# Routing logits taken from the first normalised rows, and from eight more columns of w_out

## The edit

`x` gets eight more columns for each token. They hold the first layernorm's rows times `gate`, times the standard deviation of the token. `w_out` and the bias get eight more columns too: `w_out` (and `b_out`) times `gate` with its column means taken off. The residual, on 136 columns for 128, then leaves in the eight columns the logits up to a positive factor, and the top two are taken from there; the gap of the two is multiplied by `rs3` later. `turn2` and its copy are gone; ScalarE copies the turned first rows instead, and the gate product reads that copy, with as many matmuls as before. The product with `w_out` goes into two banks and adds its bias with two matmuls for one. The split of the bias into three bf16 parts moves from VectorE to GpSimd. The opening is in another order, with 2 filler matmuls for 12, batch 0 is placed before batch 1's residual, and batch 3 leaves the opening before its product with `w_out`, while its gate product is in the opening. The slots of the steps in the tile loop are set by how many slots ahead each runs. A send now waits for `xn2` too.

```diff
+FIRST_IN_SLOTS = 3
+
+WIDE = D + E
+RANK_AT, TOTAL_AT, EARLY_AT = G * E, 2 * G * E, 2 * G * E + E
 
 GROUPS = ((0, 2), (2, 4), (4, 6), (6, 7), (7, 8))
 SD_GROUPS = ((0, 2), (2, 4), (4, 6), (6, 7), (7, 8))
...
+        def p_turned(b):
+
+            return {0: bank[3], 1: bank[4], 2: bank[0]}.get(b, bank[6])
+
+        def p_hidden(b):
+
+            return {1: bank[4], 2: bank[0]}.get(b, bank[6])
+
+        def p_halves(b):
+
+            return (bank[4], bank[5]) if b in (1, 2) else (bank[6], bank[7])
+
+        def p_attn(b, j):
+
+            half = p_halves(b)[j // (G // 2)]
+            return half[:, j % (G // 2) * WIDE:(j % (G // 2) + 1) * WIDE]
+
+        def p_choice(b):
+
+            return {0: bank[1], 1: bank[2]}.get(b, bank[3])
+
+        def p_xg(b):
+            at = EARLY_AT + E if b == FIRST_IN_SLOTS else 0
+            return p_choice(b)[:, at:at + G * E]
+
+        def p_rank(b):
+            return p_choice(b)[:, RANK_AT:TOTAL_AT]
+
+        def p_total(b):
+            return p_choice(b)[:, TOTAL_AT:EARLY_AT]
+
+        def p_early(b):
+            return p_choice(b)[:, EARLY_AT:EARLY_AT + E]
 
...
+        def batch_at(t, ahead):
+
+            b, odd = divmod(t + ahead, STEP)
+            return b + 1 if odd == 0 and FIRST_IN_SLOTS <= b + 1 < B else None
...
+            def split_bias():
+                pool.wait_ge(s_const, 1)
+                pool.wait_ge(s_bias_in, 16)
+                pool.wait_ge(s_fold, 1)
+                pool.tensor_copy(b_part[0][:], b_rows[:]).then_inc(s_split, 1)
...
+                    wait_apart(pool, a["xn2"], b + 1)
                     wait_apart(pool, a["place"], b + 1)
...
-            def turned(b):
-                act.wait_ge(a["xn2T_ps"], b + 1)
-                act.activation(xn2T[b % 2], p_second(b)[:], ACT.Copy).then_inc(a["xn2T"], 1)
-
...
+            def keep_turned(b):
+                act.wait_ge(a["xn1T_ps"], b + 1)
+                if b == 0:
+                    act.wait_ge(a["mixed"], 1)
+                wait(act, a["xg_ps"], b - 1)
+                act.activation(xn1T[b % 2], p_turned(b)[:], ACT.Copy).then_inc(a["xn1T"], 1)
+
...
+                dve.scalar_tensor_tensor(out=gate_c[:], in0=p_fold[:, 0:E], scalar=-1.0 / D,
+                                         in1=gate[:], op0=ALU.mult,
+                                         op1=ALU.add).then_inc(s_gate_c, 1)
+
+            def fold_gate():
+                dve.wait_ge(s_fold_ps, 1)
+                dve.tensor_copy(w_out_wide[:, D:WIDE], p_fold[:, E:2 * E])
+                dve.tensor_copy(b_rows[:, D:WIDE],
+                                p_fold[0:BIAS_ROWS, 2 * E:3 * E]).then_inc(s_fold, 1)
 
...
             def residual(b):
 
 
                 inverse(2, b, ROOT2, sd2, rs2)
+                dve.wait_ge(a["xg"], b + 1)
                 for j in range(G):
                     last = dve.scalar_tensor_tensor(
-                        out=x_tile(b, j), in0=p_first(b)[:, j * D:(j + 1) * D],
-                        scalar=rs2[b % 2][:, j:j + 1], in1=x_tile(b, j), op0=ALU.mult,
-                        op1=ALU.add)
+                        out=x_wide(b, j), in0=p_attn(b, j), scalar=rs2[b % 2][:, j:j + 1],
+                        in1=x_wide(b, j), op0=ALU.mult, op1=ALU.add)
                 last.then_inc(a["x1"], 1)
                 minus_mean_over_sd(nm2[:, b * G:(b + 1) * G], b, mv2, rs2).then_inc(a["nm2"], 1)
 
...
+            def gate_of_x(b):
+                roots = sd1[b][:] if b < REST else rest_root[
+                    :, (b - REST) * G:(b - REST + 1) * G]
+                dve.wait_ge(a["xg_ps"], 4 if b == 2 else b + 1)
+                if b == REST:
+                    dve.wait_ge(rest["root"], 1)
+                dve.tensor_tensor(x[:, b * G:(b + 1) * G, D:WIDE],
+                                  p_xg(b).rearrange("p (j e) -> p j e", j=G),
+                                  roots[:, :, None].broadcast_to([P, G, E]),
+                                  ALU.mult).then_inc(a["xg"], 1)
 
             def top(b):
                 n = b % 2
-                wait_apart(dve, a["gate_ps"], b + 1)
+                wait_apart(dve, a["x1"], b + 1)
                 for j in range(G):
-                    last = dve.max(top8[n][:, j, :], logits(b)[:, j, :])
+                    last = dve.max(top8[n][:, j, :], x_wide(b, j)[:, D:WIDE])
                 last.then_inc(a["top8"], 1)
+
+            def choice(b):
+                n = b % 2
                 wait_apart(dve, a["top8"], b + 1)
                 for j in range(G):
                     last = dve.max_index(choice8[n][:, j, :], top8[n][:, j, :],
-                                         logits(b)[:, j, :])
+                                         x_wide(b, j)[:, D:WIDE])
                 last.then_inc(a["choice"], 1)
-                dve.tensor_tensor(row[b % ROWS][:, :, D + 2], top8[n][:, :, 1],
-                                  top8[n][:, :, 0], ALU.subtract)
+                dve.tensor_tensor(gap[n][:], top8[n][:, :, 1], top8[n][:, :, 0],
+                                  ALU.subtract).then_inc(a["gap"], 1)
 
...
+            def a_slot(t, part):
+                to_mix, to_scan, to_sums2, to_residual, to_top, to_choose, to_put = (
+                    batch_at(t, ahead) for ahead in (17, 16, 14, 12, 11, 10, 9))
+                if part == 0:
+                    if to_sums2 is not None:
+                        start2(to_sums2)
+                    if to_residual is not None:
+                        residual(to_residual)
+                    if to_top is not None:
+                        top(to_top)
+                    if to_choose is not None:
+                        offset3(to_choose)
+                        choose(to_choose)
+                    if to_mix is not None:
+                        mix_rows(to_mix)
+                    if to_put is not None:
+                        tags(to_put)
+                        put(to_put)
+                    if to_mix is not None:
+                        gate_of_x(to_mix)
                 else:
-                    if has1:
-                        mean_var(2, b1, mv2, stats2)
-                    if has2:
-                        put(b2)
+                    if to_scan is not None:
+                        scan(to_scan)
+                    if to_residual is not None:
+                        start3(to_residual)
+                    if to_top is not None:
+                        choice(to_top)
 
...
-            constants()
             start1(1)
+            weights()
+            offset1(1)
+            fold_gate()
             mix_rows(0)
-            offset1(1)
+            start1(2)
+            start1(3)
+            offset1(2)
             scan(0)
-            start1(2)
             mix_rows(1)
-            offset1(2)
+            offset1(3)
+            start1(4)
+            gate_of_x(0)
             start2(0)
             residual(0)
             start3(0)
+            top(0)
+            offset3(0)
+            choice(0)
+            choose(0)
+            tags(0)
+            put(0)
             scan(1)
-            offset3(0)
             mix_rows(2)
+            start1(5)
+            gate_of_x(1)
             start2(1)
+            offset1(4)
             residual(1)
-            top(0)
-            choose(0)
-            sums3(1)
-            put(0)
-            mean_var(3, 1, mv3, stats3)
+            offset1(5)
+            start3(1)
+            top(1)
+            offset3(1)
+            choice(1)
+            choose(1)
+            tags(1)
+            put(1)
             scan(2)
-            offset3(1)
-            start1(3)
-            start1(4)
-            start2(2)
-            offset1(3)
-            residual(2)
-            top(1)
-            choose(1)
-            sums3(2)
-            put(1)
-            mean_var(3, 2, mv3, stats3)
-            offset1(4)
-            mix_rows(3)
-            offset3(2)
-            start1(5)
             table_start(0)
             table_end(0)
             use_tiles(0)
-            scan(3)
-            top(2)
-            choose(2)
-            start2(3)
-            put(2)
+            gate_of_x(2)
+            start2(2)
+            residual(2)
+            mix_rows(3)
+            start3(2)
             chunk_of(0)
             fetch_w1(0)
-            offset1(5)
+            top(2)
+            offset3(2)
+            choice(2)
+            choose(2)
+            tags(2)
 
...
+                pe.matmul(p_fold[:, 0:E], ones_f[:], gate[:], start=True,
+                          stop=True).then_inc(s_gate_sum, 1)
+
+            def fold_gate():
+                pe.wait_ge(s_gate_c, 1)
+                pe.matmul(p_fold[:, E:2 * E], w_out[:], gate_c[:], start=True, stop=True)
+                pe.matmul(p_fold[0:BIAS_ROWS, 2 * E:3 * E], b_cols[:], gate_c[:], start=True,
+                          stop=True).then_inc(s_fold_ps, 1)
 
...
             def times_w_out(b):
                 if b == 0:
```

(120 more changed lines are left out.)

400 lines of the change are left out of this document (193 added, 207 removed).

## What the kernel has to compute

```python
x = x + layernorm(attn(layernorm(x)))
x = x + layernorm(ffn(layernorm(x)))

# attn: a recurrence along the tokens of a batch
inp = mix * x + (1.0 - mix) * shifted
h = relu(einsum('bsd,ed->bse', inp, W_in) + b_in)
state = state * decay + h_t          # scan over the tokens
return einsum('bsd,ed->bse', states, W_out) + b_out

# ffn: top 2 of 8 experts for each token
gate_logits = einsum('bsd,de->bse', inputs, gate_kernel)
weights, selected_experts = top_k(gate_logits, 2)
weights = softmax(weights)
layer_1 = gmm(sorted_hidden, w0); layer_2 = gmm(sorted_hidden, w1)
layer_3 = gmm(silu(layer_1) * layer_2, wo)
out = sum over the two experts of layer_3 * weight
```

## Baseline

| | before |
|---|---|
| time, median of 3 runs | 296.56 us (296.32 to 296.8) |
| the profiled execution, its time | 297.26 us |
| its span in the profile | 295.5 us |
| PE (matmul) busy | 255.1 us, 86% |
| DVE busy | 209.1 us, 71% |
| ACT busy | 174.2 us, 59% |
| POOL busy | 166.1 us, 56% |
| PE busy in 0:20, 20:30, 30:40, 40:50, 50:60 us | 9.79, 6.25, 6.98, 7.25, 8.72 us |
| granted TensorE clock there | 1.00, 0.62, 0.50, 0.84, 0.51 |
| PE busy in 120:160 us, clock | 39.42 us, 1.00 |
| PE busy in 281:296 us | 0 us |

### One profiled run, no edit

How to read it: one execution, slowest core, us unless ns; L and a number is a source line. 1 busy time by engine, 2 the same in 40 slices (tenths; PEclk the granted TensorE clock), 3 DMA queues, 4 the chain that set the end, 5 groups by cost and what they waited for, 6 DMA issues and landing times.

```text
span 295.5 us, 8069 instructions
## 1 busy us (share of the span) xinstructions
PE 255.1 (86%) x2056; PEld 236.9 (80%) x2056; DVE 209.1 (71%) x939; ACT 174.2 (59%) x439; POOL 166.1 (56%) x187
## 2 busy tenths in 40 slices
PE   0767686899998999999999999899999999999900
PEld 0336344699998999999999999899999999999900
DVE  3786999788795687658756866687664343798775
ACT  3634358466656566765684485465655655658581
POOL 8000377784178757874776687577633333258740
PEclk9995568599999999999999999999999999999985
DMA  5999811313211122112212311342332214702047
GB/s 128 162 381 325 240 56 57 86 43 74 68 42 33 46 77 72 47 57 77 63 43 68 79 43 57 92 111 84 92 85 75 69 37 156 314 21 81 20 142 213
DMA packets 28139, 29.65 MB, mean 100 GB/s; under 512 B 4570, under 2 KB 21180, under 8 KB 28096
## 3 DMA queue, kind: packets, MB, share of 16 engines
q1 hardware_dynamic: 22832, 20.04, 24.1%
q0 software_dynamic: 4544, 8.97, 9.5%
q10 hardware_dynamic: 720, 0.13, 0.3%
HBM read 17.53 MB, written 12.05 MB: 100 GB/s over the span
## 4 chain that ended last, share of the span: by engine, by line
PE 62%; POOL 11%; DVE 10%; issue 8%; DMA 4%; ACT 3%; DVEq 1%; POOLq 0%; SPq 0%; ACTq 0%
PE bank L1597 34%; PE bank L1634 17%; POOL expert_rows L434 7%; PE bank L1592 2%; PE bank L1532 2%; PE bank L1548 2%; POOL pair_rows L447 2%; PE bank L1520 2%; DMA sb_x<-in_L_attn_x 1%; PE bank L1541 1%; DMA pair_rows<-sb_y_rows,sb_y_pair 1%; ACT sb_early L519 1%; PE bank L1512 1%; DVE sb_early L827 1%; DMA expert_rows<-sb_row,sb_place 1%
## 5 line engine op out<-in xcount | busy, mean ns | idle before, releaser
L1597 PE MATMUL bank<-sb_xeT,sb_w_now 128*128 128x128 f32 x1136 | 141.2, 278 | 1.2 <-DVE sb_gated L1220 1.2
L1597 PEld LDWEIGHTS bank<-sb_xeT,sb_w_now 128*128 128x128 f32 x1136 | 134.8, 195 | 3.0 <-issue 3.0
L447 POOL DMA_INDIRECT pair_rows<-sb_y_rows,sb_y_pair x71 | 72.9, 1027 | 55.4 <-ACT sb_y_rows L619 37.0
L434 POOL DMA_INDIRECT expert_rows<-sb_row,sb_place x64 | 65.4, 1022 | 47.3 <-DVE sb_place L934 28.4
L1220 DVE TENSOR_TENSOR sb_gated<-bank,sb_silu 128x512 f32<-128x512 f32 x71 | 49.0, 690 | 52.4 <-PE bank L1597 47.6
L1634 PE MATMUL bank<-sb_w_raw,sb_gated 128*128 x568 | 76.1, 277 | 2.7 <-issue 2.7
L1634 PEld LDWEIGHTS bank<-sb_w_raw,sb_gated 128*128 128x128 f32 x568 | 69.1, 192 | 3.6 <-issue 3.4
L585 ACT ACTIVATE sb_xeT<-bank 128x128 f32<-128x128 f32 x71 | 19.7, 277 | 64.0 <-PE bank L1592 63.9
L590 ACT ACTIVATE sb_silu<-bank 128x512 f32<-128x512 f32 x71 | 42.5, 598 | 20.1 <-PE bank L1597 19.9
L608 ACT ACTIVATE sb_w_now<-sb_w_raw 128x512 f32 x71 | 44.4, 626 | 0.4 <-issue 0.4
L1239 DVE COPY sb_w_now<-sb_w_raw 128x512 f32 x71 | 31.6, 445 | 1.5 <-issue 1.5
(11 more groups left out here) (179 smaller groups left out, 266.2 us busy)
## 6 DMA issues: line engine op xcount, KB each, us to landing
sb_taken_rows<-expert_rows SPq DMA_DIRECT2D x71, 65.5 KB, 1.9
sb_w_raw<-in_L_ffn_w SPq DMA_DIRECT2D x2, 2048.0 KB, 15.6
sb_pairs_early<-pair_rows SPq DMA_DIRECT2D x3, 1024.0 KB, 7.7
out_dram<-sb_x SPq DMA_DIRECT2D x3, 512.0 KB, 3.8
pair_rows<-sb_y_rows,sb_y_pair POOLq DMA_INDIRECT x71, 2.4
sb_x<-in_L_attn_x SPq DMA_DIRECT2D x4, 256.0 KB, 6.8
expert_rows<-sb_row,sb_place POOLq DMA_INDIRECT x64, 2.5
expert_rows<-sb_pad_row SPq DMA_DIRECT2D x8, 65.5 KB, 2.0
```

The costliest lines, as they stand in the source:

```text
L434: pool.indirect_dma_start(expert_rows[:, :], bass.IndirectOffsetOnAxis(ap=place[b % ROWS][:, k, j:j + 1], axis=0), row[b % ROWS][:, j, :], ...
L447: pool.indirect_dma_start(pair_rows[:, :], bass.IndirectOffsetOnAxis(ap=y_pair[group % 2][:, t % PAIRS:t % PAIRS + 1], axis=0), y_rows[slo ...
L1597: last = pe.matmul(to[:, n * P:(n + 1) * P], w[:, n * P:(n + 1) * P], x, start=True, stop=True)
```

## On the chip

New time over old: 0.9838, so faster.

| | before | after |
|---|---|---|
| time, median | 296.44 us (296.11 to 296.8) | 292.12 us (291.86 to 292.24) |
| ratio | | 0.9838, 95% interval 0.9822 to 0.9854 |
| span of the profiled execution | 295.5 us | 290.2 us |

The change takes 1.6% off.

A forecast was written before the change was run, and what follows sets the result against it. It took GpSimd's sends to bound the opening and a nearly always busy TensorE the tile loop. With 3.3 us from the opening, 2.2 from the loop and the tail unchanged, 5.5 us together gave 291.1 us, between 287.8 and 294.8.

The forecast's parts named there:

- The gain of the opening: Before the first tile: last sends, and the first tile with them, start some 3.3 us earlier; batch 0 sent 4 to 5.
- The sum for the tile loop: In the tile loop: work leaving TensorE, less work coming in, makes 2.2 us less.
- batch 1's placing: In the opening, from VectorE's and TensorE's new order: placing near 40 us, its sends near 41.
- The half clock: TensorE before the first tiles: its half clock should cost what it cost before.
- The second turn: In the tile loop: five turns of 0.57 us leave TensorE.
- the gate product that leaves: In the tile loop: one gate product of 0.79 us leaves TensorE, moving to the opening.
- batch 3's product with `w_out`: Comes into the tile loop on TensorE, adding 0.89 us and its bias 0.2.
- the wider product: In the tile loop: eight more columns and the second bias matmul add about 0.06 us per batch, five batches, 0.3.
- The prediction's lower bound: Lower end of the range, 287.8 us: reaches down for an opening that gains the whole 5 us.
- GpSimd's root behind six sends: Tile loop: TensorE waits 1.2 us in five rounds; batch 1 placed no earlier; about 297.5 us; chance of slower 0.08.

## Afterwards

### Why the prediction was right, and where its sum was not

The prediction was 291.1 us, between 287.8 and 294.8; measured were 292.12. The direction and the size hold, but in part by luck. The gain of the opening was mis-sized (3.3 us expected, 2.4 measured). The sum for the tile loop (2.2 expected, 2.7 measured) came out near only because two things that it left out, 3.3 us to the good and 3.0 to the bad, nearly cancel.

The main cause of the measured outcome has two parts of like size, by the starts of the tiles in the two traces: the first tile starts 2.4 us earlier (51.19 for 53.58 us), and the 70 tile intervals behind it take 217.7 us in place of 220.3, 2.7 us less; the tail gives the last 0.25 of the 5.3 us by which the spans differ. Inside the loop the gain comes from the second turn of the rows, which is gone (2.9 us), and from the places (the short matmuls that count the rows of each expert), which cost 3.3 us less where they now stand.

**The opening.** The prediction took 5.6 us of work off the chain between batch 0's residual and its placing, put 1.9 and an estimated 0.7 us ahead of batch 0's product with `w_out`, and expected batch 0 to be sent 4 to 5 us earlier. Its own terms give 3.0, and measured were 3.4: from the residual to the first send it is 7.2 us in place of 14.1, but the residual comes 3.5 us later (23.12 for 19.62), not 2.6. For the first tile it said some 3.3 us, because that also needs four sends of batch 1. This mechanism was right, and the term was mis-sized: the prediction put batch 1's placing near 40 and its sends at 41; they came at 41.6 and 42.4, GpSimd standing idle for 2.1 us before, and so 2.1 us earlier than in the kernel before in place of some 3.5. Not foreseen either: the register with the first tile's row is now loaded ahead of the wait for the sends. The fourth send of batch 1 starts 1.9 us earlier (46.38 for 48.32), the load of the first tile 2.5 us earlier (49.17 for 51.64). What this alone is worth was not tried, and it is not the only bound: the first tile's turn starts just as batch 3's product with `w_in` ends (49.12 to 51.19). That a later first tile costs the end is shown: with one more small DMA ahead of the first load, the first tile came 2.80 us later (2.0 of it by that DMA and its wait) and the last one 2.21 us later.

**The half clock.** The prediction said that it would cost as much as before. That held roughly: the first tile's 16 layer matmuls took 3.4 us before and 3.3 after on the chain, where later ones take 1.79, and the granted clock in 50:60 is 0.51 and 0.67. In 40:50, though, it is 0.50 where it was 0.84, and batch 3's product with `w_in`, right ahead of the first tile, takes 2.07 us for 1.13. Whether dropping ten fillers cost or saved anything was not tried.

**The second turn.** Its 0.57 us per round left, as said. What reaches the end is less: with four transposes put back in each round the slots grew by 2.1 us in all, but the last tile started only 0.87 us later, because in two of the five rounds TensorE waits for VectorE anyway.

**The places, which the prediction left at their old price.** This is the term that it missed. Before, the slot of the places cost 0.95, 0.90, 0.98, 0.93 and 1.63 us, over the 2.79 us of a plain one, for matmuls that take about 0.2. The place matmuls wait for VectorE's sums, which come just as the two layers end; the register load for the wo product stood behind them, and from the sums to the wo product it is 0.92 to 1.02 us in all five rounds, some 0.5 of it a gap in which TensorE stands idle and waits for nothing that the profile shows. The change makes the places behind the wo product, and in its five slots they cost about 3.3 us less. With nothing but the register load put first in the kernel before, it is 0.28 to 0.30 us from the sums to the wo product, all five gaps vanished, and the ratio was 0.9933 (0.991 to 0.9956), 2.0 us. With the wait alone put ahead of the load in the changed kernel, 0.89 to 1.06 us came back in all five rounds; with six short matmuls there and no late wait, no gap did. So it is the late wait, not the short work, that lays the load bare.

The Trainium skill, "DMA: Bandwidth & Descriptors", section "Latency and other measured facts", gives a floor of about 600 ns for a register load of this kind (`tensor_load`). The 0.92 to 1.02 us with the load behind the wait, less the 0.28 to 0.30 with the load ahead of it, leave 0.6 to 0.7 us, in keeping with that floor; no row here times the load by itself. The Trainium skill, "Advanced Engine Details and Errata", section "Sequencer Loop", has engine instructions wait in a queue for their semaphores while a control instruction starts executing when it is read. If the register load counts as one and had been read in time, it would be done before the sums came, and the gap would not exist. The gap is there in all five rounds, and the measurement decides. Why the load is late behind a waiting matmul, no run separates.

**What gave it back.** The terms that the prediction named for the loop come to 2.35 us as measured: 2.85 for the second turn and 0.81 for the gate product that leaves, less 1.11 for batch 3's product with `w_out` and 0.2 for the wider product (1.15 for 1.11 us in rounds without a wait). With the 3.3 us of the places the loop should gain 5.6; it gained 2.7, so 3.0 us were given back, and the prediction put that at nothing. 2.4 of them lie behind the first four tiles, whose intervals take 3.80 us over plain ones (2.79 us each) in place of 1.39, with 1.3 of matmuls of their own in both. The work deferred out of the opening goes to VectorE as well: TensorE waits 0.65 and 1.42 us for the gated rows of the first tiles, and by the fifth tile the lead of 2.4 us was down to 0. That looked like a lost early start, but the late first tile shows it is not: of the 2.80 us by which it came later, 2.24 were still there at the fifth tile.

**The range and the other side.** The prediction's lower bound was to stand for an opening that gains 5 us. With 2.2 of the loop that gives 289.4 us, and not 287.8. The way to a slower time that it named is GpSimd's root behind six sends. Its price does not come out of its terms either: 6 us of waits and none of the 3.3 us in the opening give 300.4 us, and not 297.5. VectorE does wait 2.3 us in all for that root ahead of the residual, but little of it can reach TensorE: it waits 0.7 us for the gated rows in the round of batch 4, and not at all in those of 5 and 6. What could have made the change slower was the same places with their wait ahead of the register load: with gate product and places there the ratio was 1.0067 (1.0036 to 1.0097).

Still open is how the 2.7 us of the loop split between the turn and the places: put back or taken alone, each moves the last tile by less than its own slots (0.9 us of 2.1 for the four transposes, 2.1 of 3.6 for the register load), since both free TensorE in rounds that VectorE partly sets. How much of the opening's gain the order of work brings without the new logits was not tried.

### What to carry to other kernels

A register load stands in the engine's program order. Behind a wait for a semaphore that comes late, about 0.9 us passed here from the semaphore's source to the matmul that needs the register, and 0.3 with the load ahead of the wait, even in rounds where the wait itself cost nothing. Put loads ahead of such waits; idle time "issue" right before a matmul with a register address is the sign. When work leaves a pacing engine, read slot by slot what each step costs over a plain slot: what a step costs there can be four times its own matmuls. And a sum that comes out near the measured time says little about its terms until each has been read by itself.

### What the runs showed of the hardware

- From the end of the sums on VectorE to the first wo matmul on TensorE: 0.92 to 1.02 us in five rounds of the kernel before, with the register load behind the matmuls that wait for the sums; 0.28 to 0.30 us with the load ahead of them; 0.89 to 1.06 us in the changed kernel with the bare wait ahead of the load.
- Six bf16 matmuls (128x8) ahead of a register load, with no late wait, leave no gap: they cost 0.23 to 0.24 us in three rounds, and 0.01 in two in which TensorE waits for VectorE anyway.
- After TensorE had stood idle for 3.3 us (102.40 to 105.73), the clock granted in 105.73:109.29 was 0.55 and in 109.29:112.71 it was 0.50 (1.2 GHz), and 16 layer matmuls took 3.42 us in place of 1.79.
